# Another order of the same calls on all engines and in the DMA queue of an eight-core Mamba-2 and LoRA block

## The chip, the cores and the metric

The kernel runs on the 8 cores of one Trainium2 chip. Each core takes half of the 512 rows of one of four sequences, and no core waits for another. The metric is the device time of the slowest core in microseconds (us). Names of engines: PE is TensorE, ACT is ScalarE, DVE is VectorE, POOL is GpSimd, SP is SyncE, which here only issues DMAs.

## The reference, cut to what matters

One adaLN block: modulation rows from a condition `c`, then a Mamba-2 mixer, then a router with low-rank experts. Nearly all of the time is the mixer.

```python
mod = (_silu(c) @ wmod).reshape(4, 6, 1, -1)            # sa, ca, ga, sb, cb, gb
h = _layernorm(x) * (1 + ca) + sa
proj = h @ in_proj_w.T                                  # 512 -> gate 8192, xBC 10240, dt 128
xBC = silu(conv1d(xBC, K=4, causal, depthwise) + conv_b)
hs, Bm, Cm = xBC split: 128 heads of 64, 8 groups of 128 for B and for C
dt = softplus(dt + dt_bias); dA = dt * A
# scores = C B^T * exp(cum_i - cum_j) * dt_j ; y = scores @ hs + C exp(cum) @ state + D * hs
g = y * silu(gate)
g = g * rsqrt(mean over each group of 1024 of g * g + eps) * norm_w
x = x + ga * (g @ out_w.T)
...
h = _layernorm(x) * (1 + cb) + sb
x = x + gb * (h @ W_base.T + b_base + top-2 of 8 LoRA experts)
```

## The kernel before, in words

A core holds 512 columns of positions: 256 of a prefix and its own 256, as two tiles of 128 (`MT = 2`). The 128 heads are 8 groups (`NG`). A **step T** (16 of them, `NT`) is one tile of one group; even T is the group's first tile (m = 0), odd T its second (m = 1). Each step has two halves h of 8 heads.

The projected channels come as 80 **blocks** n of 128 channels, ten for each group: B (j = 0), C (j = 1), eight of x. A step projects five blocks, s to s + 4 (`s = slot0(T) = 12 + 5 T`), so it works ahead for the next group; the lead before step 0 does blocks 0 to 11. What becomes of a block n:

- `project(n)` on PE: 12 matmuls (three products of fp16 halves, four pieces of 128) into one of three PSUM banks. It waits until the bank's user of three positions ago is finished.
- `tap0(n)` on ACT (L811) reads the bank, the first tap of the convolution; `tap(n, 1..3)` on DVE (L1109) are the others. The third frees the bank.
- `silu(n)` on ACT (L826), then `x_transposes(n)` on PE (L540, bank 3, which `scores` L550 shares), then `x_weigh(n)` on DVE (L1124, L1129), or `x_evac(n)` on ACT for B and for group 0.

What becomes of a half of heads: `decay_arg(T, h)` (L887, eight small ACTIVATEs) and `decay(T, h)` (L895, Exp) on ACT; `weigh(T, h)` on DVE (L1182); `s_head` on ACT (L904) and `s_rest` on POOL (L375; on DVE for T of 14 and 15) split the result in two fp16 halves; `intra(T, h)` on PE multiplies it with x (bank 6). `inter` (L585), `prefix_state` (L598) and `tile_state` (L604) carry the states through bank 5, and DVE empties that. `gate(T, h)` on PE and `gate_silu(T, h)` on ACT (L859) make the gate. `y_all` on DVE (L1165), `gated` on POOL (L382), `squares` on ACT (L868), `rms` on POOL (L1589 to L1595), `norm` on ACT (L874) finish y; in the next step `g_transposes` (L560), `gT_head` (L852), `gT_rest` (L1138), and `out_product` of 24 matmuls follow.

Weights arrive as pieces of 512 KB in five buffers (`load_piece` on SP, L391); ACT makes the high half (`split_hi`, L795, called `heads_of(i)` in a step) and DVE the low half (`split_lo`, L368, `rest_of(i)`). SP also loads `dec` (L401), the modulation weights (`load_wmod`, L409) and, through DRAM, the decays (L416, L418).

Silu and Exp are in different tables of ACT; the build puts an ACT_TABLE_LOAD ahead of the first of the other kind.

No scheduler reorders anything. Each engine runs its calls in the order in which its own `lead()` and `step(T)` are written, and semaphores hold an instruction until its inputs and buffers are there; all behind it on its engine wait too. SP is such a queue also: a load that waits for a buffer holds the loads behind it.

## Time and profile before

| | us |
|---|---|
| median of 3 runs (lowest, highest) | 652.68 (651.72, 671.49) |
| the profiled execution: its own time | 652.48 |
| its span on the slowest core (core 2) | 650.8 |
| spans of the 8 cores | 647.2 to 650.8 |
| mean granted TensorE clock by core | 0.966 to 0.974 |

How to read it: the span is from the first to the last instruction of a core; the run's own time is 1.7 us longer. In the timeline each row is a start, a duration, the engine, the line, and in brackets how long the engine had been idle ahead of it and what released it.

### The profile page before, as it was taken

The page shows a single profiled execution, that of the slowest core. Times are in us where ns is not written, and L with a number is a line of the kernel's source. Part 1 is how long each engine was busy: PE and PEld are TensorE (multiplying, and loading weights), DVE is VectorE, ACT ScalarE, POOL GpSimd, SP SyncE. Part 2 cuts the span into 40 slices and gives each one's busy share as a digit, 9 for nine tenths or more (in the row PEclk, how much of TensorE's full clock was granted, in tenths as well). Part 3 has the DMA queues.
Part 4 walks back from the last instruction along what each step waited for, and adds up shares of the span by engine and source line. Part 5 has one row for each costly group of instructions (what it writes and reads, how often), then busy time and mean ns, then how long its engine had stood idle before and what let it go on. Part 6 is the DMA issues. An engine that isn't in the chain of part 4 may idle for free.

```text
span 650.8 us, 9830 instructions; the slowest of 8 cores (647.2 to 650.8 us)
## 1 busy us (share of the span) xinstructions
PE 582.5 (90%) x3332; PEld 309.7 (48%) x3332; DVE 527.7 (81%) x789; ACT 504.1 (77%) x887; POOL 341.9 (53%) x283
## 2 busy tenths in 40 slices
PE   1979999869999899989998999899999999889775
PEld 1933536435554455445544555454545554444432
DVE  4059896698899888988898989898989799966845
ACT  1098898397979898897979796979697979968512
POOL 1000329356494839383939294847665585775310
PEclk9999998879999999999999999999999999999779
DMA  7613378324142615242434244424334343064000
GB/s 234 216 65 117 90 229 260 129 73 188 40 187 76 201 51 201 90 166 93 165 129 162 97 162 130 161 99 160 131 117 144 111 148 96 34 180 161 1 1 33
DMA packets 26211, 83.47 MB, mean 128 GB/s; under 512 B 3121, under 2 KB 3761, under 8 KB 26034
## 3 DMA queue, kind: packets, MB, share of 16 engines
q1 hardware_dynamic: 25314, 82.25, 37.8%
q10 hardware_dynamic: 848, 0.60, 0.3%
q8 instruction: 27, 0.44, 0.3%
q14 instruction: 22, 0.18, 0.1%
HBM read 82.18 MB, written 0.66 MB: 127 GB/s over the span
## 4 chain that ended last, share of the span: by engine, by line
PE 40%; ACT 32%; DVE 15%; issue 10%; DMA 2%; SPq 0%; POOL 0%; ACTq 0%; DVEq 0%; POOLq 0%
PE bank L512 9%; PE bank L513 9%; PE bank L514 9%; ACT dec L887 8%; DVE z L1109 5%; ACT z L811 3%; PE bank L686 3%; PE bank L604 3%; ACT L826 2%; ACT wx_hi L795 2%; ACT s_hi L904 2%; PE bank L598 2%; PE bank L560 2%; DMA wo_hi<-in_wmod 2%; ACT dec L895 2%
## 5 line engine op out<-in xcount | busy, mean ns | idle before, releaser
L1109 DVE SCALAR_TENSOR_TENSOR z<-bank,conv_c,z 128x511 f32<-128x511 f32 (+3 forms) x240 | 171.6, 718 | 35.5 <-ACT z L811 32.9
L512 PE MATMUL bank<-hT_hi,wx_hi 128*128 128x512 f16 (+1 forms) x320 | 118.3, 370 | 6.4 <-DVE z L1109 5.1
L375 POOL TENSOR_TENSOR s_lo<-dec,s_hi 128x1024 f16<-128x1024 f32 x28 | 59.7, 2133 | 121.5 <-ACT s_hi L904 121.5
L513 PE MATMUL bank<-hT_lo,wx_hi 128*128 128x512 f16 (+1 forms) x320 | 118.2, 369 | 0.0
L514 PE MATMUL bank<-hT_hi,wx_lo 128*128 128x512 f16 (+1 forms) x320 | 118.0, 369 | 0.0
L811 ACT ACTIVATE z<-bank,conv_c 128x512 f32<-128x512 f32 x80 | 59.7, 748 | 61.0 <-PE bank L514 60.8
L887 ACT ACTIVATE dec<-dec,cols 128x128 f32<-128x128 f32 x256 | 77.8, 386 | 0.8 <-DMA dec<-cum_dram 0.8
L1534 POOL TENSOR_TENSOR xdt<-xall,cols 128x512 f32<-128x512 f32 x32 | 40.2, 1257 | 64.7 <-DVE pw L1412 61.8
L1182 DVE TENSOR_TENSOR dec<-dec,sc 128x1024 f32<-128x1024 f32 x32 | 52.2, 1631 | 16.2 <-ACT dec L895 15.4
L382 POOL TENSOR_TENSOR g_sb<-g_sb,sg 128x512 f32<-128x512 f32 x28 | 41.6, 1484 | 34.7 <-ACT sg L859 21.8
L1545 POOL TENSOR_TENSOR xdt_lo<-xdt,xdt_hi 128x512 f16<-128x512 f32 x32 | 47.9, 1498 | 18.2 <-ACT xdt_hi L912 18.2
L368 DVE SCALAR_TENSOR_TENSOR wx_lo<-raw,wx_hi 128x1024 f16<-128x1024 f32 x40 | 54.3, 1358 | 2.8 <-ACT wx_hi L795 2.8
L540 PE MATMUL bank<-ident,z 128*128 128x128 f32 x256 | 39.6, 278 | 18.4 <-DVE xall L1129 11.6
L512 PE MATMUL bank<-wo_hi,gT_hi 128*128 128x512 f16 x128 | 49.7, 388 | 2.6 <-DVE gT_lo L1138 1.4
L512 PEld LDWEIGHTS bank<-hT_hi,wx_hi 128*128 128x128 f16 x320 | 31.4, 98 | 41.3 <-DVE z L1109 8.8
L512 PE MATMUL bank<-wg_hi,hT_hi 128*128 128x512 f16 x128 | 49.8, 389 | 0.0
L513 PE MATMUL bank<-wg_lo,hT_hi 128*128 128x512 f16 x128 | 49.7, 388 | 0.0
L514 PE MATMUL bank<-wo_hi,gT_lo 128*128 128x512 f16 x128 | 49.5, 387 | 0.0
L513 PE MATMUL bank<-wo_lo,gT_hi 128*128 128x512 f16 x128 | 49.5, 387 | 0.0
L514 PE MATMUL bank<-wg_hi,hT_lo 128*128 128x512 f16 x128 | 49.3, 385 | 0.0
L514 PEld LDWEIGHTS bank<-hT_hi,wx_lo 128*128 128x128 f16 x320 | 31.3, 98 | 34.6 <-issue 0.3
L368 DVE SCALAR_TENSOR_TENSOR wg_lo<-raw,wg_hi 128x1024 f16<-128x1024 f32 x32 | 46.8, 1480 | 0.0
(193 smaller groups left out, 1368.9 us busy)
## 6 DMA issues: line engine op xcount, KB each, us to landing
raw<-in_w SPq DMA_DIRECT2D x104, 512.0 KB, 6.5
dec<-cum_dram SPq DMA_DIRECT2D x32, 512.0 KB, 5.5
wo_hi<-in_wmod SPq DMA_DIRECT2D x6, 512.0 KB, 7.6
wo_lo<-in_wmod SPq DMA_DIRECT2D x6, 512.0 KB, 6.5
xall<-in_x SPq DMA_DIRECT2D x4, 256.0 KB, 6.3
wg_hi<-in_wb SPq DMA_DIRECT2D x1, 1024.0 KB, 12.7
z<-gate_dram SPq DMA_DIRECT2D x2, 256.0 KB, 14.1
z<-in_x SPq DMA_DIRECT2D x2, 256.0 KB, 15.0
```

The source lines that it names most:

```text
L368: ins = V.scalar_tensor_tensor(lo, r, scale, hi, op0=ALU.mult, op1=ALU.subtract)
L375: e.tensor_tensor(s_lo[:, h, :], dec_buf(T, h), s_hi[:, h, :], ALU.subtract).then_inc(slo_done, 1)
L382: e.tensor_tensor(gh, gh, sg[:, h, :], ALU.mult).then_inc(gm_done, 1)
L512: mm(out_ap, ah, bh, start=(k == 0), stop=False)
L513: mm(out_ap, ah, bl, start=False, stop=False)
L514: last = mm(out_ap, al, bh, start=False, stop=(k == n_k - 1))
L811: A(z[:, n % NZ, 0:w], proj[pos % NPB][:, 0:w], ACT.Identity, bias=conv_b(g, j), scale=conv_w(g, j, 3)).then_inc(tap0_done, 1)
L887: r = A(dk, dk, ACT.Relu, bias=minus_cum[:, k:k + 1])
L1109: V.scalar_tensor_tensor(z[:, n % NZ, s:w], proj[pos % NPB][:, 0:w - s], conv_w(g, j, 3 - s), z[:, n % NZ, s:w], op0=ALU.mult, op1=ALU.add ...
L1182: V.tensor_tensor(dv, dv, sc[:, T % 2, :].unsqueeze(1).to_broadcast([P, HH, P]), ALU.mult).then_inc(s_done, 1)
L1534: G.tensor_tensor(hview(xdt[:, h, :], HP), half(main_x(g, m), h), heads(col(T, 1, h), HP), ALU.mult).then_inc(xdt_done, 1)
L1545: G.tensor_tensor(xdt_lo[:, h, :], xdt[:, h, :], xdt_hi[:, h, :], ALU.subtract).then_inc(xlo_done, 1)
```

## The change

It adds and removes no call. It writes the same calls in another order, in the steps on PE, ACT, DVE, POOL and SP, and in the lead of PE, ACT, DVE and SP. The core of the diff:

```diff
@@ SP, lead @@
+                load_piece(PRO_PIECES[5])
+                sp.dma_start(dcol[:], d_in.partition_broadcast(P)).then_inc(d_ld, 16)
+                load_piece(PRO_PIECES[6])
                 load_wmod(2)
-                load_piece(PRO_PIECES[5])
-                load_piece(PRO_PIECES[6])
                 load_piece(PRO_PIECES[7])
                 load_piece(PRO_PIECES[8])
-                load_wmod(3)
                 load_piece(PRO_PIECES[9])
                 load_piece(PRO_PIECES[10])
+                load_wmod(3)
...
                 load_wmod(4)
+                load_wmod(5)
+
                 decay_consts()
-                load_wmod(5)
@@ SP, step @@
                 piece(T, 0)
+                gate_rows(T)
+                load_dec(T + 1, 0)
                 piece(T, 1)
-                load_dec(T + 1, 0)
+                piece(T, 2)
                 load_dec(T + 1, 1)
-                piece(T, 2)
                 piece(T, 3)
                 last_pieces(T)
                 piece(T, 4)
-                gate_rows(T)
-                end_loads(T)
-
                 piece(T, 5)
                 piece(T, 6)
+                end_loads(T)
@@ PE, step @@
+                project(s + 1)
                 intra(T, 0)
-                project(s + 1)
                 scores(T + 1)
                 project(s + 2)
                 x_transposes(s + 1 - LAG)
...
+                gate(T, 1)
                 x_transposes(s + 2 - LAG)
-                intra(T, 1)
                 if m == 0:
                     tile_state(g, 0)
...
-                gate(T, 1)
                 project(s + 3)
+                intra(T, 1)
@@ PE, lead @@
+                project(8)
                 dt_transposes()
                 x_transposes(5)
-                project(8)
@@ ACT, step @@
+                silu(s - 1)
+                x_evac(s - LAG)
                 squares(T - 1, 1)
                 tap0(s)
-                x_evac(s - LAG)
                 heads_of(0)
-                silu(s - 1)
                 s_head(T, 1)
+                x_evac(s + 1 - LAG)
                 decay_arg(T + 1, 0)
                 x_head(T, 1)
-                silu(s)
                 tap0(s + 1)
                 gate_silu(T, 0)
-                x_evac(s + 1 - LAG)
+                norm(T - 1)
+                silu(s)
                 heads_of(1)
-                norm(T - 1)
                 tap0(s + 2)
-                silu(s + 1)
                 gT_head(T - 1, 0)
                 heads_of(2)
+                x_evac(s + 2 - LAG)
                 heads_of(3)
-                x_evac(s + 2 - LAG)
                 x_head(T + 1, 0)
                 gT_head(T - 1, 1)
+                silu(s + 1)
+                silu(s + 2)
                 x_evac(s + 3 - LAG)
-                squares(T, 0)
                 tap0(s + 3)
                 gate_silu(T, 1)
+                squares(T, 0)
                 heads_of(4)
+                heads_of(5)
                 tap0(s + 4)
-                heads_of(5)
-                silu(s + 2)
                 silu(s + 3)
+                decay(T + 1, 0)
                 heads_of(6)
-                decay(T + 1, 0)
+                x_evac(s + 4 - LAG)
                 decay_arg(T + 1, 1)
-                x_evac(s + 4 - LAG)
@@ ACT, lead @@
+                x_head(0, 0)
+                x_evac(8)
                 silu(9)
-                x_evac(8)
-                silu(10)
                 x_evac(9)
                 decay_arg(0, 0)
+                silu(10)
                 decay(0, 0)
-                x_head(0, 0)
                 decay_arg(0, 1)
                 decay(0, 1)
+                s_head(0, 0)
+
                 copy_row(5)
-                s_head(0, 0)
@@ DVE, step @@
+                weigh(T, 1)
                 x_weigh(s - LAG)
-                weigh(T, 1)
...
                 tap(s, 3)
+                mask_scores(T + 1)
                 tap(s + 1, 1)
-                mask_scores(T + 1)
...
-                if T >= DVE_LAST:
-                    gate_product(dve, V, T, 1)
...
+                if T >= DVE_LAST:
+                    gate_product(dve, V, T, 1)
                 weigh(T + 1, 0)
+                rest_of(6)
                 if DVE_LAST <= T + 1 < NT:
                     scores_rest(dve, V, T + 1, 0)
-                rest_of(6)
@@ DVE, lead @@
+                tap(5, 3)
                 split_lo(dve, V, PRO_PIECES[4])
-                tap(5, 3)
@@ POOL, step @@
+                x_rest(T, 1)
                 s_rest(T, 1)
-                x_rest(T, 1)
                 x_dt(T + 1, 0)
+                x_rest(T + 1, 0)
                 scale_state(T, 0)
                 gated(T, 0)
-                x_rest(T + 1, 0)
```

The leads have some twenty more swaps of neighbours of this kind.

What the built program shows of it, at three places. First ACT, at the border between step 8 and step 9: from `tap0(56)`, the last of step 8, to `squares(8, 1)` of step 9. Before:

```order
L811 ACTIVATE z<-bank,conv_c 128x512
L795 ACTIVATE wg_hi<-raw 128x1024
L826 ACTIVATE z<-z 128x512 x2
L795 ACTIVATE wx_hi<-raw 128x1024
L895 ACT_TABLE_LOAD
L895 ACTIVATE dec<-dec 128x1024
L887 ACTIVATE dec<-dec,cols 128x128 x8
L904 ACTIVATE s_hi<-dec 128x1024
L895 ACTIVATE dec<-dec 128x1024
L868 ACTIVATE junk,sumsq<-g_sb 128x512
```

and after:

```order
L811 ACTIVATE z<-bank,conv_c 128x512
L826 ACTIVATE z<-z 128x512
L895 ACT_TABLE_LOAD
L895 ACTIVATE dec<-dec 128x1024
L795 ACTIVATE wx_hi<-raw 128x1024
L887 ACTIVATE dec<-dec,cols 128x128 x8
L904 ACTIVATE s_hi<-dec 128x1024
L895 ACTIVATE dec<-dec 128x1024
L826 ACT_TABLE_LOAD
L826 ACTIVATE z<-z 128x512
L868 ACTIVATE junk,sumsq<-g_sb 128x512
```

One silu (of block s + 2) and one split have gone from behind `tap0(s + 4)` to ahead of it, the last split now follows the first Exp, and the load of the Silu table with `silu(s - 1)` stands ahead of `squares` and the next step's `tap0`.

Second, DVE in the first part of step 9 (numbers are those of the PSUM banks: bank 0 holds block s, bank 2 block s + 1). Before:

```order
L1109 SCALAR_TENSOR_TENSOR z<-bank0,conv_c,z 128x509
L1109 SCALAR_TENSOR_TENSOR z<-bank2,conv_c,z 128x511
L1174 TENSOR_TENSOR sc<-bank3,tri 128x128
L1165 SCALAR_TENSOR_TENSOR g_sb<-bank6,g_sb 128x512
L1109 SCALAR_TENSOR_TENSOR z<-bank2,conv_c,z 128x510
```

and after:

```order
L1109 SCALAR_TENSOR_TENSOR z<-bank0,conv_c,z 128x509
L1174 TENSOR_TENSOR sc<-bank3,tri 128x128
L1109 SCALAR_TENSOR_TENSOR z<-bank2,conv_c,z 128x511
L1165 SCALAR_TENSOR_TENSOR g_sb<-bank6,g_sb 128x512
L1109 SCALAR_TENSOR_TENSOR z<-bank2,conv_c,z 128x510
```

The masking of the next tile's scores (L1174), which empties bank 3, has gone ahead of the first tap of block s + 1.

Third, PE in the middle of step 9 (bank 4 takes the transposes of g, bank 6 is `intra`'s, bank 1 the gate's). Before:

```order
L585 MATMUL bank5<-state,CT 128x512
L560 MATMUL bank4<-ident,g_sb 128x128 x4
L540 MATMUL bank3<-ident,z 128x128 x4
L512 MATMUL bank6<-xdt_hi,s_hi 128x64
...
L560 MATMUL bank4<-ident,g_sb 128x128 x4
L512 MATMUL bank1<-wg_hi,hT_hi 128x512
```

and after:

```order
L585 MATMUL bank5<-state,CT 128x512
L560 MATMUL bank4<-ident,g_sb 128x128 x4
L512 MATMUL bank1<-wg_hi,hT_hi 128x512
...
L540 MATMUL bank3<-ident,z 128x128 x4
L560 MATMUL bank4<-ident,g_sb 128x128 x4
L512 MATMUL bank2<-hT_hi,wx_hi 128x512
```

The second gate stands between the two transposes of g and ahead of those of block s; `intra(T, 1)` has gone behind the projection of block s + 3 (bank 2).

## Rows read from the trace of the kernel before

**Rows 1.** The page: busy time, share of the span and number of instructions by engine.

```profile
PE 582.5 (90%) x3332; PEld 309.7 (48%) x3332; DVE 527.7 (81%) x789; ACT 504.1 (77%) x887; POOL 341.9 (53%) x283
```

**Rows 2.** Windows (start:end, length, busy of PE, PEld, DVE, ACT, POOL, clock, DMA) of one pair.

```profile
216.60:284.40 67.80, 64.59 (x389) 33.74 (x388) 60.69 (x88) 58.93 (x105) 43.07 (x35) 1.00 0.39 138
```

**Rows 3.** Timeline of PE: the same place three pairs apart, and stalls of one pair.

```profile
217.55 0.63 PE L540 MATMUL bank<-ident,z 128*128 128x128 f32 x4 [0.36 <-DVE sc L1174]
...
409.43 0.63 PE L540 MATMUL bank<-ident,z 128*128 128x128 f32 x4 [0.74 <-DVE xall L1129]
...
417.88 0.39 PE L512 MATMUL bank<-hT_hi,wx_hi 128*128 128x512 f16 x1 [0.86 <-DVE z L1109]
...
421.02 0.63 PE L540 MATMUL bank<-ident,z 128*128 128x128 f32 x4 [0.37 <-DVE sc L1174]
...
425.48 0.66 PE L560 MATMUL bank<-ident,g_sb 128*128 128x128 f32 x4 [0.43 <-DVE gT_lo L1138]
```

**Rows 4.** Timeline of ACT in the pair of steps 8 and 9.

```profile
374.75 1.04 ACT L895 ACTIVATE dec<-dec 128x1024 f32<-128x1024 f32 x1
375.70 0.61 ACT L868 ACTIVATE junk<-g_sb 128x512 bf16<-128x512 f32 x1
...
378.51 1.28 ACT L826 ACT_TABLE_LOAD   x1
379.81 0.42 ACT L826 ACTIVATE CT<-z 128x256 f32<-128x256 f32 x1
...
388.34 0.63 ACT L826 ACTIVATE z<-z 128x512 f32<-128x512 f32 x1
...
396.70 0.78 ACT L811 ACTIVATE z<-bank,conv_c 128x512 f32<-128x512 f32 x1 [3.02 <-PE bank L514]
...
406.13 2.43 ACT L887 ACTIVATE dec<-dec,cols 128x128 f32<-128x128 f32 x8
...
410.36 0.61 ACT L868 ACTIVATE junk<-g_sb 128x512 bf16<-128x512 f32 x1
...
423.20 0.62 ACT L826 ACTIVATE z<-z 128x512 f32<-128x512 f32 x1
...
431.41 0.78 ACT L811 ACTIVATE z<-bank,conv_c 128x512 f32<-128x512 f32 x1 [3.04 <-PE bank L514]
```

**Rows 5.** Timeline of DVE in the same pair.

```profile
375.82 2.31 DVE L1182 TENSOR_TENSOR dec<-dec,sc 128x1024 f32<-128x1024 f32 x1 [0.96 <-ACT dec L895]
...
388.46 0.75 DVE L1109 SCALAR_TENSOR_TENSOR z<-bank,conv_c,z 128x511 f32<-128x511 f32 x1
...
390.32 3.69 DVE L368 SCALAR_TENSOR_TENSOR wg_lo<-raw,wg_hi 128x1024 f16<-128x1024 f32 x2
...
396.51 0.68 DVE L1138 TENSOR_TENSOR gT_lo<-bank,gT_hi 128x512 f16<-128x512 f32 x1
...
406.26 1.23 DVE L1182 TENSOR_TENSOR dec<-dec,sc 128x1024 f32<-128x1024 f32 x1 [0.91 <-ACT dec L895]
...
419.92 0.75 DVE L1109 SCALAR_TENSOR_TENSOR z<-bank,conv_c,z 128x511 f32<-128x511 f32 x1 [2.10 <-ACT z L811]
...
429.96 0.69 DVE L1138 TENSOR_TENSOR gT_lo<-bank,gT_hi 128x512 f16<-128x512 f32 x1
```

**Rows 6.** Timelines of lead and steps 0, 1: DVE, two rows of ACT, PE.

```profile
69.22 2.32 DVE L1109 SCALAR_TENSOR_TENSOR z<-bank,conv_c,z 128x511 f32<-128x511 f32 x3 [1.85 <-ACT z L811]
...
67.40 0.63 ACT L826 ACTIVATE z<-z 128x512 f32<-128x512 f32 x1 [1.37 <-DVE z L1109]
...
103.34 2.45 ACT L887 ACTIVATE dec<-dec,cols 128x128 f32<-128x128 f32 x8 [0.80 <-DMA dec<-cum_dram]
...
138.13 1.09 PE L540 MATMUL bank<-ident,z 128*128 128x128 f32 x4 [5.55 <-DVE xall L1129]
```

**Rows 7.** Timeline, tail: PE's wait for the norm of step 14, and ACT's split.

```profile
604.66 1.12 PE L560 MATMUL bank<-ident,g_sb 128*128 128x128 f32 x4 [4.04 <-ACT g_sb L874]
...
602.25 1.32 ACT L795 ACTIVATE wo_hi<-raw,nw 128x512 f16<-128x512 f32 x2
```

More of the change, by code:

```diff
@@ L1012, in lead @@
                 split_hi(PRO_PIECES[0])
+                split_hi(PRO_PIECES[1])
                 dt_bias()
                 dt_exp()
-                split_hi(PRO_PIECES[1])
                 split_hi(PRO_PIECES[2])
@@ L1021, in lead @@
                 tap0(2)
+                tap0(3)
                 x_evac(0)
+                x_evac(1)
                 silu(1)
-                tap0(3)
                 silu(2)
                 tap0(4)
-                x_evac(1)
                 split_hi(PRO_PIECES[3])
+                split_hi(PRO_PIECES[4])
+                tap0(5)
                 dt_decays()
-                tap0(5)
+                x_evac(2)
                 silu(3)
-                split_hi(PRO_PIECES[4])
-                x_evac(2)
                 silu(4)
+                x_evac(3)
                 silu(5)
-                x_evac(3)
                 tap0(6)
@@ L1040, in lead @@
                 x_evac(4)
+                tap0(7)
+                split_hi(PRO_PIECES[6])
                 silu(6)
                 x_evac(5)
-                split_hi(PRO_PIECES[6])
-                tap0(7)
                 split_hi(PRO_PIECES[7])
@@ L1050, in lead @@
                 split_hi(PRO_PIECES[8])
+                split_hi(PRO_PIECES[9])
                 silu(8)
-                split_hi(PRO_PIECES[9])
                 x_evac(7)
@@ L1430, in lead @@
                 dt_log1p(3)
+                tap(3, 1)
                 dt_log1p(4)
                 dt_log1p(5)
-                tap(3, 1)
+                split_lo(dve, V, PRO_PIECES[3])
                 dt_scan()
-                split_lo(dve, V, PRO_PIECES[3])
                 dt_last()
@@ L1444, in lead @@
                 tap(5, 2)
+                tap(5, 3)
                 split_lo(dve, V, PRO_PIECES[4])
[L1446 removed]
                 tap(6, 1)
                 tap(6, 2)
+                split_lo(dve, V, PRO_PIECES[5])
                 tap(6, 3)
[L1450 removed]
+                tap(7, 1)
                 lay_columns()
[L1452 removed]
                 tap(7, 2)
@@ L1465, in lead @@
                 tap(10, 2)
+                split_lo(dve, V, PRO_PIECES[9])
                 tap(10, 3)
-                split_lo(dve, V, PRO_PIECES[9])
                 tap(11, 1)
                 split_lo(dve, V, PRO_PIECES[10])
-                mask_scores(0)
-                split_lo(dve, V, PRO_PIECES[11])
                 tap(11, 2)
                 prefix_state(0, 0)
+                split_lo(dve, V, PRO_PIECES[11])
+                mask_scores(0)
+                weigh(0, 0)
                 tap(11, 3)
-                weigh(0, 0)
             lead()
```

13 lines of the change are left out of this document (5 added, 8 removed).

## The prediction, written before the changed kernel was run

> **What bounds the kernel now.** The page first: no engine is full, but PE is near it (90%), ahead of DVE and ACT [rows 1]. Then the timeline of PE, for its rhythm: the wait for the masked scores stands at 217.55 and again at 421.02 [rows 3], three pairs of steps later, so a pair takes 203.47 / 3 = 67.8 us with a jitter of hundredths. Twelve middle steps are six such pairs, 407 of 651 us, and whatever the change does to a pair counts six times. Over one pair PE is busy for 64.6 of 67.8 us, DVE 60.7, ACT 58.9, at full clock [rows 2]. PE's idle time is small stalls, each a wait for a buffer or a result that ACT or DVE brings: 0.74, 0.86, 0.37 and 0.43 us in the pair shown [rows 3]. With the issue gap that a stall leaves behind it (0.1 to 0.2 us each) and three smaller ones, I count 4.3 us in a pair; work alone would take PE 63.5 us.
>
> Then the timelines of ACT and DVE side by side [rows 4, 5], for why those are late though neither is full. They hand work to and fro. ACT idles 3.02 us ahead of `tap0(55)` and 3.04 ahead of `tap0(60)`, for a projection; DVE idles 2.10 for `tap0(58)` and 0.91 for the Exp of `decay(9, 0)`. So ACT is idle in the middle of a step, and at its end it is the one that is late.
>
> **The change, in a middle pair.** I follow the chain that goes round the pair and price the new order with the durations of the old rows, which hold the same instructions. Latest releasers first.
>
> - ACT from 375.70 to 388.34, the end of `tap0(54)` [rows 4]: 12.6 us without idle time. The new order has the same set in this stretch: `silu(s - 1)` with its table load to the front, `norm` ahead of `silu(s)`. No gain and no loss at its end. Inside it `tap0(52)` comes 2.3 us later; DVE needs it only after `weigh(8, 1)`, which runs from 375.82 for 2.31 us, and `y_inter` [rows 5], so DVE waits about 0.4 us there and has that back at `mask_scores`.
> - DVE from 388.46 to 396.51, the end of `tap(54, 3)` [rows 5]: 8.05 us, same calls, same order. No gain.
> - ACT from there to the end of `decay(9, 1)` at 410.36 [rows 4]: 13.85 us now. In the new order `silu(53)` already filled the idle time, `silu(54)` starts at once, and nothing in the rest waits for PE: projection 55 ends 1.3 us sooner, since `intra(8, 1)` (0.7) is behind it and the stalls between the transposes are covered by the gate. What is left is work, each priced to the next one's start: six of 1024 columns at 0.95 (374.75 to 375.70), `decay_arg` 2.35 (its 2.43 less the overlap), table load 1.3 [rows 4], and six of 512 columns at 0.5 to 0.65, 3.4 together: 5.7 + 2.35 + 1.3 + 3.4 = 12.8. Gain 1.05.
> - ACT from 410.36 to 423.20 [rows 4], again the same set: no gain. DVE from there to 429.96 [rows 5]: 6.7 us, no gain. `mask_scores` and the first tap swap inside DVE's 2.10 us of waiting, so the mask is done in it: that takes PE's 0.37 us wait away and is free.
> - ACT from 429.96 to the end of `decay(10, 1)`, which by the period is 375.70 + 67.8 = 443.5: 13.5 us. Work alone, with `silu(58)` already done: 11.8. Gain 1.8.
>
> Together 2.85 us in a pair; four hand-overs that now end a wait cost some 0.1 each, which leaves **2.5 us: a pair of 65.3**. PE's 63.5 fit under it, so PE is not the next bound; DVE waits less for the Exp of `decay(T + 1, 0)` (0.91 us goes, since the Exp stands ahead of `split_hi` 6 and behind one silu less), `x_weigh(54)` comes sooner, and with it goes the 0.74 us stall. What is late next is ACT itself.
>
> What it puts in the way: `y_all(T, 1)` on DVE waits for `intra(T, 1)`, which moved behind projection s + 3, and the three taps of that block are queued behind `y_all`. By these rows `intra` ends at about 396 in step 8, and DVE comes to `y_all` behind a split at about 398; in step 9 some 2.5 us are left. On POOL `x_rest(T + 1, 0)` now stands ahead of `gated` and waits for ACT; `squares(T, 0)` on ACT has moved behind the second gate's silu, so that nobody is late. SP's moves let two pieces pass a load that waits for POOL; no ACT row of a middle step waits for a DMA, so they are costed at nothing, covered by that distance.
>
> Five and a half pairs have all their blocks (step 13 projects none of its last): 5.5 x 2.5 = **-13.8 us**.
>
> **Lead and steps 0 and 1.** DVE is nearly gapless from 69.22 on. The 1.85 us that it waits there come from ACT, whose `silu(5)` waited 1.37 us for `tap(5, 3)` [rows 6]; that tap now goes ahead of a split of 1.1 us, so DVE restarts some 1.5 us sooner, and carries it to step 0. `dt_transposes` behind projection 8 meets DVE's `lay_columns` in time. Against that: `copy_row(5)` comes behind `s_head(0, 0)` (1.0 us) and PE's modulation waits for it, and one more 1 MB load now goes ahead of the decays' way through DRAM, and the load of `dec(1, 0)` is behind that. ACT waits 0.80 us for that now [rows 6] and may wait 2 more. In step 0 the late `tap0(13)` hides most. PE's 5.55 us wait at 138.13 is for DVE, which has modulation and masks ahead of it in both orders, so it stays and moves with DVE. I take **-1.6** for all up to there (between +3, if the loads are late and nothing hides it, and -3, if both moves pay in full), and **-0.5** for step 1.
>
> **Tail.** In step 14 nothing that PE waits for moves. In step 15 PE waits 4.04 us for `norm(14)`, and ACT has a double split of 1.2 us right ahead of it [rows 7], which now follows. Then the gate covers the wait for the split of g. **-1.7 us** (bounds 0 and -3).
>
> Sum: -13.8 - 1.6 - 0.5 - 1.7 = -17.6. Against the profiled execution's own time of 652.48 that is 634.9, and as the median of the runs, 652.68, is 0.2 above, **635 us** (-2.7%).
>
> **Two rules weighed.** The Silu table load takes 1.28 us, from 378.51, and the silu behind it starts at 379.81, 1.30 later [rows 4]. The Trainium skill, page "ScalarE: Activation LUTs", section "What ACT_TABLE_LOAD costs", counts a drain of about 1.38 us on top; by it, moving the load ahead of `tap0(s)` would delay DVE by that much more in each of 14 steps, and the sum would be +1.7, no gain. The trace shows no such gap, so I go by the row.
>
> DVE's `weigh` takes 1.23 us at 406.26 and 2.31 at 375.82; two splits take 3.69 at 390.32 [rows 5], while POOL is at work. The Trainium skill, page "SBUF — State Buffer", section "SBUF: two separate sides", has DVE and GpSimd share one pair of ports under an exclusive lock, where the loser blocks; the trace agrees. That is the mechanism of the second rival.
>
> **The rivals.**
>
> 1. *PE becomes the bound.* If ACT's new slack is larger than I count, all 4.3 us of a pair go: 5.5 x 4.3 = 23.7, with lead, step 1 and tail 27.5: 625 to 628. Against it: ACT has 58.9 us of work in the pair and hand-overs on top.
> 2. *Half the gain is eaten.* The new phases lay DVE's masks and splits beside POOL's. One instruction of each step that takes 2.3 instead of 1.2 us on the chain costs 1.1, so 1.5 a pair net: the pair is 66.5 to 66.8, and the sum 5.5 x 1.2 + 2.5 = 9: 640 to 649. For it: the spread in rows of DVE. Against it: ACT, not DVE, holds most of the chain.
> 3. *Slower.* `tap0(s)` stands behind a table load and a silu, 1.8 us in each step, and frees the bank of `project(s + 2)` only through three taps. It decides if DVE reaches `tap(s, 1)` before `tap0(s)` ends: from the end of `decay(T, 1)` ACT needs 3.2 to 3.7 us, DVE 2.9 with a long `weigh` and 1.8 with a short one. If it turns short and the Exp at the step's end comes no sooner, each of 14 steps loses about 0.9: +12.6, less 4 of lead and tail: 661. Against it: a short `weigh` ends DVE's work sooner too.
> 4. *Nothing changes*, as the stalls only change places: 648 to 655.
>
> **How the numbers follow.** Forecast 0.58 (630 to 640), rival 1 0.07, rival 2 0.20, rival 4 0.08, rival 3 0.07. The range leaves out half of rival 1, rivals 3 and 4: 627 to 648. Two per cent, about what a measurement tells from no change, is 13 us: faster below 639.6. Faster: 0.58 + 0.07 less 0.01 for the forecast's upper edge, 0.64; same: 0.20 + 0.08 + 0.01, 0.29; slower 0.07.
>
> **What would show it.** Right: a pair of 65 to 65.6 us in PE's timeline; no wait of 3 us on ACT ahead of `tap0`; PE's stalls for L1129 and L1174 gone; DVE's wait for L895 gone; DVE restarting near 67.7 in the lead; norm(14)'s wait near 3 us. Wrong: a wait of DVE for PE ahead of L1165 (`intra` too late), waits of DVE for L811 above 2 us at the head of steps (rival 3), ACT rows of L887 or L795 that wait for a DMA, or a pair of 67 and more.

## The result, and the profile after

| | before | after |
|---|---|---|
| median (lowest, highest), us | 652.68 (651.72, 678.15) | 645.59 (644.22, 695.20) |
| the profiled execution's own time | 652.48 | 644.24 |
| its span on the slowest core | 650.8 | 642.5 |
| spans of the 8 cores | 647.2 to 650.8 | 636.5 to 642.5 |

The changed kernel takes 7.1 us less: ratio 0.9888, 95% interval 0.9873 to 0.9904. Forecast were 17.6 less, 635 (627 to 648). The sign and the range held, the size did not: 7.1 is well under half of it, and under the 13 us from which the prediction called the kernel faster. (The few executions far above the rest, in which the cores of one die ran at a lower clock, are left out of the ratios.)

The page, engine line, to be held against [rows 1]: the work is the same.

```profile
PE 583.5 (91%) x3332; PEld 307.1 (48%) x3332; DVE 524.9 (82%) x789; ACT 503.2 (78%) x887; POOL 340.9 (53%) x283
```

To see where the time went I took the end of `decay(T, 1)` in ACT's timeline of all eight cores, and the mean over the cores. As `decay(T + 1, 1)` is the last of ACT's Exps in step T, the first stretch is the lead and step 0, the second steps 1 to 12, the third step 13 to the end. The forecast is by its own terms: 1.6 for the lead and step 0, 0.5 for step 1 and 13.8 for steps 2 to 12, 1.7 for the tail. Step 13 is in none of them.

| stretch | before | after | difference | forecast |
|---|---|---|---|---|
| start to `decay(1, 1)` | 136.5 | 137.3 | +0.8 | -1.6 |
| from there to `decay(13, 1)` | 406.9 | 394.5 | -12.4 | -14.3 |
| from there to the end | 105.4 | 108.8 | +3.4 | -1.7 |

So the middle came nearly as forecast; the two ends lost 4.2 us where 3.3 were to be won. The cores also differ more at the end (107.6 to 110.7 us, before 105.1 to 105.6), and the slowest one is the time.

**The middle.** DVE's timeline (start, duration, instruction, idle time and releaser), the same place in steps 8 and 10: 65.77 us apart, before 67.8 [rows 3].

```profile
367.82 2.31 DVE L1182 TENSOR_TENSOR dec<-dec,sc 128x1024 f32<-128x1024 f32 x1 [0.19 <-ACT dec L895]
...
433.59 2.31 DVE L1182 TENSOR_TENSOR dec<-dec,sc 128x1024 f32<-128x1024 f32 x1 [0.19 <-ACT dec L895]
```

The window of this pair (length, busy time of PE, PEld, DVE, ACT, POOL), which answers [rows 2]: PE is busy for 64.5 of 65.8 us.

```profile
367.80:433.58 65.78, 64.49 (x390) 33.57 (x389) 60.55 (x87) 58.88 (x105) 43.41 (x35) 1.00 0.49 137
```

PE's larger stalls in it; those of [rows 3] are gone or small:

```profile
370.78 1.98 PE L598 MATMUL bank<-xall,Btok 128*128 128x512 f32 x4 [0.31 <-DVE yin L1145]
...
400.25 0.63 PE L540 MATMUL bank<-ident,z 128*128 128x128 f32 x4 [0.22 <-DVE xall L1129]
...
408.38 0.39 PE L512 MATMUL bank<-hT_hi,wx_hi 128*128 128x512 f16 x1 [0.46 <-DVE z L1109]
```

ACT, which answers [rows 4]: no wait of 3 us for a projection ahead of `tap0` any more, but two ahead of `silu(s + 2)`, for DVE's last tap.

```profile
388.09 0.63 ACT L826 ACTIVATE z<-z 128x512 f32<-128x512 f32 x1 [2.37 <-DVE z L1109]
...
393.02 0.63 ACT L826 ACTIVATE z<-z 128x512 f32<-128x512 f32 x1
393.67 1.28 ACT L895 ACT_TABLE_LOAD   x1
394.96 1.06 ACT L895 ACTIVATE dec<-dec 128x1024 f32<-128x1024 f32 x1
...
421.58 0.63 ACT L826 ACTIVATE z<-z 128x512 f32<-128x512 f32 x1 [3.09 <-DVE z L1109]
```

DVE, which answers [rows 5], with POOL beside it:

```profile
382.24 2.35 DVE L368 SCALAR_TENSOR_TENSOR wg_lo<-raw,wg_hi 128x1024 f16<-128x1024 f32 x2
...
386.71 0.69 DVE L1158 TENSOR_TENSOR state<-state,bank 128x512 f32<-128x512 f32 x1 [0.80 <-POOL state L1574]
...
390.68 2.30 DVE L1109 SCALAR_TENSOR_TENSOR z<-bank,conv_c,z 128x511 f32<-128x511 f32 x3
...
414.08 0.75 DVE L1109 SCALAR_TENSOR_TENSOR z<-bank,conv_c,z 128x511 f32<-128x511 f32 x1 [0.48 <-ACT z L811]
...
415.94 3.63 DVE L368 SCALAR_TENSOR_TENSOR wo_lo<-raw,nw,wo_hi 128x512 f16<-128x512 f32 x4
```

```profile
383.36 2.24 POOL L1545 TENSOR_TENSOR xdt_lo<-xdt,xdt_hi 128x512 f16<-128x512 f32 x1 [1.65 <-ACT xdt_hi L912]
385.57 1.03 POOL L1574 TENSOR_TENSOR state<-state,cdec 128x512 f32<-128x512 f32 x1
```

The forecast split the pair's gain into 1.05 for the even step and 1.8 for the odd, less hand-overs. Measured: even 34.67 to 33.42, odd 33.15 to 32.36, that is 1.25 and 0.8. The odd step's four splits take 3.63 us here; the same four take 2.73 in the trace of before.

### The profile page after: what moved, and what is told of

Read it like the earlier page. It is cut to its first block, busy times and chain, and to the rows that moved or that the text cites. A ratio compares the mean times of both kernels' runs of the same rounds, so it can differ in the third digit from the quotient of the medians.

```text
span 642.5 us, 9831 instructions; the slowest of 8 cores (636.5 to 642.5 us)
## 1 busy us (share of the span) xinstructions
PE 583.5 (91%) x3332; PEld 307.1 (48%) x3332; DVE 524.9 (82%) x789; ACT 503.2 (78%) x887; POOL 340.9 (53%) x283
## 4 chain that ended last, share of the span: by engine, by line
ACT 25%; issue 20%; DVE 19%; PE 18%; POOL 14%; DMA 3%; SPq 0%; ACTq 0%; POOLq 0%; DVEq 0%
DVE wo_lo L368 6%; ACT dec L887 5%; DVE z L1109 5%; PE bank L512 4%; PE bank L513 3%; PE bank L514 3%; ACT z L811 3%; POOL g_sb L1559 3%; PE bank L686 3%; POOL s_lo L375 2%; ACT wo_hi L795 2%; ACT s_hi L904 2%; POOL xdt L1534 2%; DMA wo_hi<-in_wmod 2%; ACT L895 1%
## 5 line engine op out<-in xcount | busy, mean ns | idle before, releaser
L375 POOL TENSOR_TENSOR s_lo<-dec,s_hi 128x1024 f16<-128x1024 f32 x28 | 59.9, 2141 | 108.8 <-ACT s_hi L904 108.8
L826 ACT ACTIVATE z<-z 128x512 f32<-128x512 f32 x64 | 40.2, 628 | 44.2 <-DVE z L1109 44.1
L1534 POOL TENSOR_TENSOR xdt<-xall,cols 128x512 f32<-128x512 f32 x32 | 34.3, 1073 | 65.4 <-DVE pw L1412 59.9
L512 PE MATMUL bank<-wo_hi,gT_hi 128*128 128x512 f16 x128 | 51.1, 399 | 5.6 <-DVE wo_lo L368 4.1
L368 DVE SCALAR_TENSOR_TENSOR wx_lo<-raw,wx_hi 128x1024 f16<-128x1024 f32 x40 | 54.6, 1366 | 1.0 <-ACT wx_hi L795 1.0
L368 DVE SCALAR_TENSOR_TENSOR wo_lo<-raw,nw,wo_hi 128x512 f16<-128x512 f32 x64 | 52.6, 873 | 0.0
L1182 DVE TENSOR_TENSOR dec<-dec,sc 128x1024 f32<-128x1024 f32 x32 | 49.3, 1541 | 3.5 <-ACT dec L895 3.4
L513 PE MATMUL bank<-wo_lo,gT_hi 128*128 128x512 f16 x128 | 51.2, 400 | 0.0
L382 POOL TENSOR_TENSOR g_sb<-g_sb,sg 128x512 f32<-128x512 f32 x28 | 38.4, 1370 | 19.2 <-DVE g_sb L1165 19.2
```

The lines of the kernel that those rows point to most:

```text
L368: ins = V.scalar_tensor_tensor(lo, r, scale, hi, op0=ALU.mult, op1=ALU.subtract)
L375: e.tensor_tensor(s_lo[:, h, :], dec_buf(T, h), s_hi[:, h, :], ALU.subtract).then_inc(slo_done, 1)
L512: mm(out_ap, ah, bh, start=(k == 0), stop=False)
L513: mm(out_ap, ah, bl, start=False, stop=False)
L826: A(dst, z[:, n % NZ, lo:w], ACT.Silu).then_inc(xc_done, 1)
L1182: V.tensor_tensor(dv, dv, sc[:, T % 2, :].unsqueeze(1).to_broadcast([P, HH, P]), ALU.mult).then_inc(s_done, 1)
```

## Experiments

Each kernel ran beside the kernel before on the same chip. "Ends" is the mean end of `decay(1, 1)`; "pair" is a middle pair; "tail" is `decay(13, 1)` to the end over the cores; "mean" is the mean span of all cores over the executions that the ratio rests on.

| kernel | time | ratio to before | ends | pair | tail | mean |
|---|---|---|---|---|---|---|
| before | 652.68 | 1 | 136.5 | 67.83 | 105.1-105.6 | 649.7 |
| after | 645.59 | 0.9888 | 137.3 | 65.78 | 107.6-110.7 | 640.8 |
| e1 leads old | 644.20 | 0.9832 | 137.1 | 65.77 | 107.6-110.8 | 639.5 |
| e2 steps old | 655.81 | 1.0017 | 138.7 | 67.82 | 105.2-105.8 | 650.6 |
| e3 steps 13-15 old | 640.61 | 0.9783 | 138.0 | 65.77 | 102.4-105.1 | 636.0 |
| e7 leads, 13-15 old | 639.56 | 0.9797 | 137.5 | 65.77 | 102.3-104.5 | 635.7 |
| e4 POOL old | 649.57 | 0.9924 | 137.0 | 66.30 | 107.6-111.0 | 644.0 |
| e11 PE old | 656.69 | 1.0030 | 137.9 | 66.69 | 105.3-108.0 | 646.8 |
| e12 ACT old | 650.73 | 0.9967 | 136.8 | 66.49 | 108.2-113.1 | 645.7 |
| e13 DVE old | 645.61 | 0.9862 | 137.1 | 65.84 | 107.6-110.8 | 641.5 |
| e14 one silu back | 645.93 | 0.9872 | 137.1 | 65.78 | 107.5-110.8 | 640.5 |
| e18 less PE work | 641.64 | 0.9817 | 137.3 | 65.78 | 103.0-107.2 | 637.1 |
| e19 before, less PE | 652.65 | 0.9977 | 137.3 | 67.40 | 104.3-105.2 | 646.5 |
| e5 SP lead old | 645.39 | 0.9866 | 138.8 | 65.77 | 107.6-110.8 | 640.5 |
| e6 DVE lead old | 646.14 | 0.9890 | 138.5 | 65.78 | 107.5-110.7 | 641.8 |
| e8 step 13 old | 644.80 | 0.9863 | 137.8 | 65.78 | 102.2-108.1 | 637.0 |
| e15 ACT, step 13 old | 644.78 | 0.9851 | 138.6 | 65.78 | 106.1-110.7 | 640.0 |
| e16 one gate back | 644.56 | 0.9849 | 137.3 | 65.77 | 105.3-108.3 | 640.3 |
| e17 leads, step 13 old | 639.97 | 0.9779 | 137.1 | 65.78 | 102.3-103.9 | 634.4 |
| e9 leads, 13, 15 old | 638.75 | 0.9775 | 137.3 | 65.78 | 104.1-104.5 | 635.2 |

The intervals of the ratios are 0.0015 to 0.0034 to either side. The ends scatter by about 1 us from run to run.

### Which stretch holds the loss

**e1** and **e2**: each kernel takes one side's order for the leads and the other's for the steps.

```diff
# e1: lead() of PE, ACT, DVE, SP as before; e2: step(T) of all engines as before
```

> The new order in the steps, the old order in the leads of PE, ACT, DVE and SP. Theory A (the new leads bring nothing net: ACT waits 2.23 us for a piece that now stands behind wmod(3), 2.62 us for dec(1,0) behind the slower way through DRAM, and DVE 4.26 us for the prefix state that now stands ahead of the last split, mask and weigh): this kernel is as fast as the changed one or up to 2.5 us faster, 643 to 646 us, with decay(1,1) ending at or before 137.5. Rival B (the new leads do bring about 2 us and it is step 0's new order that gives them back): this kernel is 2 us slower than the changed one, 647 to 648, with decay(1,1) ending at 139.5 to 140.

> The new order in the leads alone, the old order in all steps. Theory A: nothing or a small loss against the kernel before, 652 to 654 us, decay(1,1) ending at 138 to 139.5. Rival B: 650 to 651 us, decay(1,1) ending at 136 to 136.5. In both cases the pair of steps stays at 67.8 us and the tail is that of before, since the leads end with step 0.

With the old leads the ratio is 0.9832 (0.9803 to 0.9861), 3.6 us better than after, though the mean over the cores is only 1.3 better. With the new leads alone it is 1.0017 (0.9997 to 1.0037): no gain. Theory A holds: the new leads cost about 1 us in the mean (1.3 under the new steps, 0.9 under the old ones).

**e3** and **e7**: steps 13 to 15 in the old order, e7 with the old leads too.

```diff
-            for T in range(NT):
-                step(T)
+            for T in range(NT):
+                (step_old if T >= 13 else step)(T)
```

> The changed kernel with the old order on all engines in steps 13, 14 and 15 only. Between decay(13,1) and the end the changed kernel took 4.9 us longer than the one before. Theory A (the new order is bad where a step has fewer projections: silu(79) of step 13 waits for its third tap with the silu and squares of the gate queued behind it, and in step 15 the last gate stands ahead of the transposes of g and runs at half clock): 4 to 6 us faster than the changed kernel, 640 to 642. Rival B (the tail is set by what does not change its order, such as the last norm and the output product, or by the clock in it, and the lead of 13 us is lost to the old limits there): within 1.5 us of the changed kernel, 644 to 647.

> The new order in steps 0 to 12 alone; the leads and steps 13 to 15 as before. If the two losses are independent, the ratios add: 0.9888 - 0.0056 - 0.0105 = 0.973, that is 635 to 636 us. If they are one and the same (what the lead saves is taken by the tail's clock), it stays at the better of the two, 0.978, 639 us.

e3 brings back 6.9 us by its ratio (0.9783, 0.9754 to 0.9812) and 4.8 in the mean over the cores: theory A, and the tail is the larger loss. e7 came at 0.9797 (0.9771 to 0.9824), not at the sum of 635 to 636 but at the other figure, 639. In the mean it is just 0.3 us better than e3, so the two gains don't add. That the tail's clock takes what the lead saves, as that expectation had it, is not shown.

### What holds the middle pair

**e4, e11, e12, e13**: the changed kernel with one engine's `step` in the old order.

> The changed kernel with POOL's steps in the old order (x_rest behind s_rest and behind gated). The changed pair takes 65.78 us, 0.5 more than forecast, and DVE waits 0.80 us for POOL's scaled state in even steps. Theory A (the new order on POOL costs these 0.5 us through that wait and through splits of 3.63 us beside it): pair of 65.2 to 65.4 and 2.5 to 3 us faster, 642.5 to 643.5. Rival B (POOL's order is what the rest of the new order needs: the low half of x comes earlier for intra): pair of 66 or more and 1 to 6 us slower, 647 to 652. Rival C: POOL's order is off the path, within 1 us.

> The changed kernel with PE's steps in the old order (intra ahead of the projections, the second gate behind both transposes of g). Theory A (the gain of a middle pair, 67.83 to 65.78 us, comes from ACT's order, PE only follows): pair of 65.8 to 66.3, mean span within 3 us of the changed kernel. Rival B (PE's own order brings a good part, as the gate covers the waits ahead of the transposes): pair of 66.8 or more, mean span 6 us or more above it.

> The changed kernel with ACT's steps in the old order (table load and silu(s-1) behind tap0(s), silu(s+2) behind tap0(s+4), the last split ahead of the first Exp). Theory A (ACT's order carries the gain of the pair): pair of 67.3 or more, time 653 us or more. Rival B (the other engines' orders carry half or more of it): pair of 66.8 or less, 651 or less.

> The changed kernel with DVE's steps in the old order (x_weigh ahead of weigh(T,1), the masks behind the first tap of block s+1, the last split behind weigh). With one engine's steps old the pair took: PE 66.68 us, ACT 66.50, POOL 66.33, against 65.78 changed and 67.83 before. Theory A (the changed pair is bound by PE, idle for 1.28 us of it, and each engine's old order only opens one or two of its stalls again): DVE's old order reopens the waits for the masks and for x_weigh, pair of 66.2 to 66.8. Rival B (DVE's order carries what the other three do not, and the odd step's 0.8 us that none of them took back): pair of 67 or more, odd step 33.1.

POOL's old order costs 0.5 us a pair: rival B, at the lower end. Its timeline, and DVE's beside it, at the place of 382.24 above:

```profile
382.70 3.79 DVE L368 SCALAR_TENSOR_TENSOR wg_lo<-raw,wg_hi 128x1024 f16<-128x1024 f32 x2
...
383.13 2.27 POOL L382 TENSOR_TENSOR g_sb<-g_sb,sg 128x512 f32<-128x512 f32 x1
```

`gated` now runs at once beside DVE's two splits; these take 3.79 us instead of 2.35. DVE loses 1.44 and saves its wait of 0.80 for the scaled state: 0.6, and the pair is 0.5 longer. That is the mechanism of my second rival, switched on by moving two calls of another engine.

PE's old order costs 0.9 us a pair on five cores, between theory A and rival B, and 6.0 in the mean span, as rival B had it. Three cores run in a slower rhythm, 68.3 us a pair with odd steps of 33.8: core 1 up to step 6, core 3 up to step 8, core 5 up to step 12. That puts the slowest core, and so the time, behind the kernel before; what sets the rhythm stays open. PE's stalls on core 0 are back, such as these:

```profile
415.87 0.63 PE L540 MATMUL bank<-ident,z 128*128 128x128 f32 x4 [0.87 <-DVE xall L1129]
```

ACT's old order costs only 0.7: rival B. DVE's order is worth 0.06, less than either expectation. No single engine holds the odd step's 0.8: it stays in all four, 32.3 to 32.5 us (33.2 before; PE's on its five cores). The parts 0.9, 0.7, 0.5 and 0.1 add up to 2.2, near the 2.05 that came, but they lie almost wholly in the even step, which gained only 1.25. So they are not shares of the gain: with any of three engines back in the old order, a third to three quarters of the even step's gain goes.

**e14** puts one call of ACT back.

```diff
                 silu(s + 1)
-                silu(s + 2)
                 x_evac(s + 3 - LAG)
...
                 tap0(s + 4)
+                silu(s + 2)
                 silu(s + 3)
```

> The changed kernel with one call of ACT put back: silu(s+2) from behind silu(s+1) to behind tap0(s+4). In the changed trace ACT waits 2.4 and 3.1 us ahead of it for tap(s+2,3) of DVE, with the evacuation, tap0(s+3), the gate's silu and the squares queued behind. Theory A (the step of my forecast: the silu fills ACT's idle time and so takes its 0.65 us off the busy end of each step): pair 1.2 to 1.4 us longer, 67.1, 7 us slower, 652 to 653. Rival B (in front of it ACT idles as long as it did for tap0(s+3) before, so nothing is filled): pair within 0.3 of 65.8, and the tail gains 2 us in step 13, where the queue behind that silu is what is late: 643 to 645.

The pair is 65.78 again, as rival B had it (its 2 us in step 13 came as 1.1, and the time did not move), and the step of my forecast by which this silu fills idle time is refuted. Nor is the table's place a cost: the load takes 1.28 us and the Exp starts 1.29 behind it (393.67, 394.96 above).

**e18** and **e19** take work from PE alone; the gate's first low product is left out, so what these two return is not the block's output.

```diff
-                    mm(out_ap, ah, bl, start=False, stop=False)
+                    if k != skip:
+                        mm(out_ap, ah, bl, start=False, stop=False)
```

> The changed kernel with one of the 12 matmuls of every gate left out (the first chunk's product with the low half), so the output is not the reference's. A middle pair has four gates, a matmul starts 0.216 us behind the one before it: 0.86 us less work for TensorE in a pair, none less for any other engine. Theory A (the changed pair is bound by TensorE, busy without a gap for 64.5 of 65.78 us): the pair falls by 0.7 to 0.9, to 64.9 to 65.1 us, and the mean span by 4 to 6. Rival B (the chain of hand-overs between ACT and DVE, by which the forecast reckoned 65.3, holds it): the pair stays within 0.2 of 65.78.

> The kernel before with the same matmul of every gate left out, the output again not the reference's. There TensorE has 3.2 us of gaps in a pair of 67.83. Theory A (the old pair is bound by the hand-overs, which wait for TensorE at two places, tap0(s+3) with 3.02 us, so that only the gate ahead of these counts): the pair falls by 0 to 0.45 us, 67.4 to 67.8. Rival B (TensorE is in series with the others there too): it falls by 0.8 or more, to 67.0 or less.

Here my theory fell. With 0.86 us less work the changed pair stays at 65.78 on all cores, while PE is busy for 0.9 less:

```profile
368.42:434.20 65.78, 63.59 (x386) 33.20 (x384) 60.56 (x87) 58.90 (x104) 43.40 (x35) 1.00 0.41 137
```

So PE, 98% busy, is not what holds the pair (the kernel gains 3.7 us in its mean, nearly all at the tail: 108.8 to 105.5). Before, the pair falls by 0.43: half of the work, the upper end of theory A.

What holds it is a ring of hand-overs that the kernels after, e14 and e18 share. Read from the rows above, from ACT's wait at 421.58 one pair earlier (355.81):

- ACT without idle time from 355.81 to `x_head`'s end at 383.29: 27.5 us;
- POOL's `x_rest` and `scale_state` (383.36, 385.57), and DVE, released by it at 386.71, without idle time to the end of the three taps at 392.98: 9.7;
- ACT from `silu(55)` at 393.02 to `tap0(59)`'s end at 414.05: 21.0;
- DVE from 414.08, through the splits at 415.94, to `tap(59, 3)`'s end at 421.54: 7.5.

Together 65.7 us. POOL's `x_rest` takes 2.24 us there, beside DVE's splits, and 1.16 at 377.46 without them; by these rows the 0.80 that DVE waits is this stretch. ACT's 2.37 us ahead of `silu(54)` lie beside this ring, not on it. In e14 the same two hand-overs stand, 4.45 us later on that core's clock: DVE released by POOL, and ACT's `silu(55)` now visibly waiting for DVE's taps:

```profile
391.15 0.69 DVE L1158 TENSOR_TENSOR state<-state,bank 128x512 f32<-128x512 f32 x1 [0.80 <-POOL state L1574]
```

```profile
397.47 0.63 ACT L826 ACTIVATE z<-z 128x512 f32<-128x512 f32 x1 [0.24 <-DVE z L1109]
```

No kernel was run with `scale_state` ahead of `x_rest(T + 1, 0)` but the rest of POOL's new order kept; by the ring it should bring up to 0.8 us a pair. That is argued, not shown.

### The lead

**e5** and **e6** put the lead of SP, and of DVE, back alone.

> The changed kernel with the order of loads in SP's lead as before (wmod(3) ahead of pieces 9 to 11, wmod(5) behind the decays' way through DRAM). With all four leads old, the changed kernel was 0.56% (3.6 us) faster. Theory A (the loads are what the new lead loses by: ACT's wait for piece 11 and the late prefix of step 0): this kernel is 2 to 4 us faster than the changed one, 641.5 to 643.5 us, no ACT wait for a raw piece, decay(1,1) at a median over the cores of 135 to 136 (137.6 now). Rival B (DVE's and ACT's order at the end of the lead is what it loses by): within 1 us of the changed kernel, decay(1,1) 137 to 138.

> The changed kernel with DVE's lead as before (the first state's copy behind the last split and the masks; split 4 ahead of tap(5,3)). Theory A (the loads are at fault): no gain, 645 to 647 us. Rival B (DVE, which waits 4.26 us for the prefix state with split 11, the mask and weigh(0,0) behind it, is at fault): 1 to 3 us faster than the changed one, with PE's wait of 2.63 us ahead of L540 at 85.3 gone or the mask ahead of 85.

Neither changes the time by more than the scatter, so neither part alone is the cause. With all four new leads and the new steps (or all but one engine's), `decay(0, 1)` ends 1 to 2 us sooner (mean over the cores 92.6 to 94.1 us, against 95.1 to 95.3 with the old leads and new steps, and 94.4 in the kernel before) and step 0 takes 43.6 to 44.7 us, against 41.8 to 42.2. The traces show three ways in which the gain goes.

First, on four cores of the changed kernel ACT waits in the lead for a piece, which SP now loads later: 0.69 to 3.01 us. PE waits for ACT and then runs its next fp32 matmuls slower (on core 4 `prefix_state` takes 3.39 us, 1.88 in the kernel before). From DVE's restart in the lead to the end of `decay(0, 1)` these cores take 27.7 to 29.4 us, the others 26.3 to 26.8, and all cores of the kernel before 27.1 or 27.2. Core 4, ACT and PE:

```profile
82.67 1.06 ACT L795 ACTIVATE wx_hi<-raw 128x1024 f16<-128x1024 f32 x1 [2.23 <-DMA raw<-in_w]
```

```profile
87.21 3.39 PE L598 MATMUL bank<-xall,Btok 128*128 128x512 f32 x4
```

Second, `copy_row(5)` now runs behind `s_head(0, 0)`, and modulation(4) waits for it: it starts 1.5 us behind the end of `decay(0, 1)`, before 0.5. So on core 1 (`decay(0, 1)` ends at 89.4):

```profile
90.90 3.82 PE L686 MATMUL bank<-silu_c,wo_hi 128*128 128x1 f32 x32 [0.40 <-ACT acc L916]
```

Third, TensorE's clock. Windows of 36 us from the end of `decay(0, 1)` on core 0 of e1, core 7 of the changed kernel and core 0 of the changed kernel (the clock is the third number from the right):

```profile
95.50:131.50 36.00, 34.20 (x210) 19.86 (x208) 25.53 (x38) 25.15 (x42) 20.10 (x15) 0.91 0.46 146
```

```profile
94.70:130.70 36.00, 34.12 (x212) 19.95 (x210) 24.07 (x37) 24.19 (x38) 19.64 (x15) 0.91 0.41 122
```

```profile
92.20:128.20 36.00, 34.04 (x193) 21.14 (x192) 20.79 (x29) 20.93 (x35) 20.23 (x15) 0.81 0.36 119
```

Their step 0 takes 41.6, 42.6 and 45.8 us. At the same clock of 0.91 the new leads cost 1.0 us, the late modulation. A core at 0.86 takes 1.6 us more, with the old leads as with the new, and one at 0.81 3.2 more. Of the eight cores of the kernel before one was at 0.86; of the changed kernel three were, and two at 0.81. (Its core 2, late by a piece, takes 43.9 us at 0.91.) No kernel with `copy_row(5)` alone put back was run, so the shares are read from traces and not isolated.

### The tail

**e8**: all engines old in step 13 alone. **e15**: ACT alone, there alone. **e16**: one call of PE, in step 15.

```diff
-                gate(T, 1)
+                if T < NT - 1:
+                    gate(T, 1)
...
                 g_transposes(T - 1, 1)
+                if T == NT - 1:
+                    gate(T, 1)
```

> The changed kernel with step 13 alone in the old order. With steps 13 to 15 old, 6.9 us came back (0.9783 against 0.9888). Theory A (most of the tail's loss is step 13, where one projection fewer leaves ACT to wait for tap(79,3) with a gate's silu and squares behind it; decay(14,0) ends 24.5 us after decay(13,1) instead of 22.6): 2 to 4 us faster than the changed one, 642 to 644, decay(14,0) - decay(13,1) = 22.6. Rival B (it is step 15's gate ahead of the transposes of g, at half clock): under 2 us of gain here, the rest in the stretch behind decay(15,1).

> The changed kernel with ACT alone in the old order, in step 13 alone. With all engines old in step 13, decay(14,0) ended 22.6 us after decay(13,1) (24.5 changed, 22.6 before). Theory A (ACT's silu(79), which waits 3.09 us for its tap with five calls queued behind, is what step 13 loses by): 22.6 to 23.0, mean span over the cores 3 to 4 us below the changed kernel's 640.8. Rival B (DVE's splits of 3.64 us beside POOL and PE's waits for them): 24 or more, mean span within 1 us.

> The changed kernel with one call of PE put back in step 15 alone: gate(15,1) behind the transposes of g(14,1). In the changed trace that gate runs at half clock for 5.1 us ahead of the transposes, on which the output product of step 14 waits. Theory A (the gate in front costs the tail 2 to 3 us): mean span 638 to 639, decay(15,1) to the end 51 to 54 us on all cores instead of 53.4 to 56.5. Rival B (the clock has fallen there before, in PE's wait for norm(14), and the gate only changes places with that): mean span 640.5 to 641.5.

Step 13 is most of it: with it old, `decay(14, 0)` ends 22.6 us after `decay(13, 1)`, as before (24.5 in the changed kernel), and the mean span falls by 3.8 us. But two cores were at 642 to 644 us and the time hardly moved (644.80). ACT alone brings 0.7 of the 1.9 us (23.8), e14 had brought 1.1 (23.4): between the two expectations, with a mean span 0.8 below, as rival B had it. The rest lies with the other engines; PE's waits in step 13 of the changed kernel, the first 0.62 for the masks before, the second 1.24, are

```profile
551.72 0.63 PE L540 MATMUL bank<-ident,z 128*128 128x128 f32 x4 [1.80 <-DVE xall L1129]
...
554.29 0.46 PE L512 MATMUL bank<-wo_hi,gT_hi 128*128 128x512 f16 x1 [1.95 <-DVE wo_lo L368]
```

The gate in step 15 (e16) is worth 0.5 us in the mean span, less than theory A had it. From the end of `decay(15, 1)` on all cores now take 53.5 to 53.9 us; in the changed kernel five took 56.3 or 56.4 and three 53.2 to 53.4. So it takes 2.6 us off the ones and adds 0.4 to the others.

e8 is the kernel that shows what the two kinds of core are. PE's timeline of core 1 (span 632.6) and core 0 (642.6), the wait for norm(13) in step 14:

```profile
567.81 0.66 PE L576 MATMUL bank<-ident,g_sb 128*128 128x128 f32 x4 [2.34 <-ACT g_sb L933]
```

```profile
571.95 1.12 PE L576 MATMUL bank<-ident,g_sb 128*128 128x128 f32 x4 [2.33 <-ACT g_sb L933]
```

The wait is the same to a hundredth, but behind it the clock has fallen from 2.4 to 1.2 GHz on core 0 alone (granted 0.70 in the next 5 us, 1.00 on core 1). The windows from there to just ahead of step 15's last such wait, core 1 and then core 0:

```profile
567.80:600.80 33.00, 27.98 (x180) 14.33 (x180) 25.49 (x33) 23.42 (x41) 18.73 (x18) 0.95 0.24 73
```

```profile
571.90:609.30 37.40, 32.34 (x182) 15.97 (x183) 25.63 (x33) 23.52 (x41) 17.86 (x18) 0.82 0.28 101
```

The same work, but for two matmuls, takes 4.4 us longer, PE's busy time being longer by as much. Of the 10.0 us between the two spans, 4.1 stood ahead of this wait and 1.6 came behind these windows.

**e17** and **e9** add the old leads, to see whether these two kinds are set by them, and whether step 15's old order keeps the cores together.

> The leads and step 13 as before, all other steps in the new order. With the new leads and step 13 old, six cores took 102.3 to 103.7 us from decay(13,1) to the end and two took 108; a core of each kind is the same up to PE's wait of 2.34 us for norm(13) in step 14, behind which the transposes run at half clock on the slow one. Theory A (it is chance which cores fall): a mix again, mean span 634 to 636, the slowest core and so the time 640 to 643. Rival B (the old leads set the phase of every core so that none falls): 102.3 on all cores, mean 633.5, time 637 to 638.

> The leads and steps 13 and 15 as before, steps 0 to 12 and 14 in the new order. With step 13 alone old, most cores took 102.3 us from decay(13,1) to the end and two took 108; with 13 to 15 old most took 104.4. Theory A (step 14's new order is the better one, and step 15's old one keeps the cores out of the 108): 102 to 103 on all cores, mean span 633 to 634, time 636 to 637.5 us. Rival B (whether TensorE's clock falls around the last gate decides, and that follows no step's order alone): both kinds of core again, mean 635 to 637, time 639 to 643.

In e17 all cores took 102.3 to 103.9, without one at 108: nearly rival B's cores, though its time and mean came 2 and 1 us above rival B's numbers, the mean in theory A's range. In e9 all took 104.1 to 104.5, not the 102 to 103 of theory A, but so evenly that its time, 638.75, is the lowest of all: ratio 0.9775 (0.9751 to 0.9800), some 14.7 us or 2.25% under the kernel before, and 1.1% under the changed one. From e3, e7 and e17 it can't be told apart. Whether the old leads put the cores of e17 on the good side, or chance did, is not settled by one trace each: the ends of `decay(1, 1)` overlap with those of e8. The other executions, of which only the spans are known, speak for the leads: of e8's 40 cores 12 took more than 638 us, of e17's 40 two, of e9's 48 one.

## Why the prediction was right and wrong

**The middle pair: right in mechanism, 0.5 us too much.** A pair of 65.78 where 65.3 was forecast, by the round of ACT and DVE that I followed; ACT's 3 us waits for projections, PE's stalls for L1129 and L1174 (down to 0.22 and none) and most of DVE's wait for L895 went as said. 5.5 pairs of 2.5 were to bring 13.8; steps 2 to 12 brought 11.5, and step 1 0.9 where 0.5 was forecast. Two things were mis-sized, both by POOL. I wrote of `x_rest(T + 1, 0)` ahead of `gated` that "nobody is late"; POOL's state is late by 0.80 us for DVE, and that hand-over lies on the ring. And in the odd step the four splits beside POOL's `x_rest` and `gated` take 0.9 us more than in the trace of before. The forecast had 0.35 for four hand-overs in all. That was rival 2 ("half the gain is eaten"), and it took a fifth of the pair's gain, not half. Also wrong was what in ACT's order pays: not the silu moved into idle time (e14).

**PE's share: a wrong reading that did no harm.** I took PE's work alone as 63.5 us of a pair. It is busy for 64.5 of 65.8, so the gaps in the pair before were worth 3.2 us (67.8 less 64.6), not 4.3, and rival 1's price of 4.3 a pair could not have come. That PE is not the bound was right, as e18 showed against my own later theory.

**Lead and step 0: -1.6 forecast, +0.8 measured; the first failed step.** The part that I had looked at came: DVE's wait of 1.85 us is 0.23 now, and in the mean over the cores it restarts at 65.7 us, 67.2 before. Core 4:

```profile
66.58 1.53 DVE L1109 SCALAR_TENSOR_TENSOR z<-bank,conv_c,z 128x511 f32<-128x511 f32 x2 [0.23 <-ACT z L811]
```

`decay(0, 1)` still ends 1.3 us sooner, but step 0 takes 2.1 us more (44.2 against 42.1). The step that failed is "in step 0 the late `tap0(13)` hides most": the 1.0 us of `copy_row(5)` shows in full, and the clock, of which the forecast had no term, brings about as much again. The late loads, the other counter-term, are paid by the four cores that wait for a piece. ACT's longer wait for `dec(1, 0)`, "may wait 2 more", is not what costs: on the cores of the kernel before it is anything from none to 4.62 us and step 0 takes 41.8 to 42.0 on seven of them. The +0.8 itself is within the scatter of the ends (e19, with the order of before, ended at 137.3 too); what is clear of it is that no 1.6 was won.

**Tail: -1.7 forecast, +3.4 measured; the larger failed step.** What I had looked at came in part: norm(14)'s wait fell from 4.04 to 2.83 us. I looked at step 15 alone. Step 13, left out of the 5.5 pairs because it has one block fewer, got no term, which puts it at nothing; it takes 24.5 us instead of 22.6, +1.9, of which ACT's moved silu is 1.1 (e14). The rest, +1.5, comes behind it. There the gate between the transposes, half-clocked behind that very wait (0.63 us a matmul), sends g later to the output product, so that PE waits again:

```profile
592.79 1.12 PE L560 MATMUL bank<-ident,g_sb 128*128 128x128 f32 x4 [2.83 <-ACT g_sb L874]
593.70 0.63 PE L512 MATMUL bank<-wg_hi,hT_hi 128*128 128x512 f16 x1
...
602.25 0.59 PE L512 MATMUL bank<-wo_hi,gT_hi 128*128 128x512 f16 x1 [2.12 <-DVE wo_lo L368]
```

My bounds for the tail, 0 and -3, excluded a loss without a reason for it.

**Rival 3** (slower, through `tap0(s)` late) did not come: DVE waits 0.59 us for it at 371.31, as the forecast had it (0.4).

## What to carry to other kernels

An order of work that is tuned for the steady state should be laid down only where the steady state is: here the new order in steps 0 to 12 with the old one around it is worth 2.0% (e7), with step 14 as well 2.2% (e9, not to be told apart), the new one everywhere 1.1%. An engine that is 98% busy need not be the bound; take a little work from it alone and see whether the period moves. And where the slowest of many cores is the time, look at all of them: e8 gains 3.8 us in the mean, leaves two cores behind, and its time falls by 0.8.
